# Residual summed in HBM ahead of the down projection, front loads reordered, and group magnitudes summed in four column quarters of TensorE

## The diff under test

Residual: y goes to a buffer in HBM, x is added to it there by eight transfers between loads of the up weights, and the down projection's residual tiles are read from that buffer, slice by slice. Front: the norm weight is loaded as one row and spread over the partitions by four matmuls with a column of ones; the tables for the rotation are loaded behind the qkv weights and scaled later; rounding of most qkv units is split in two passes that stand one slot apart, one slot earlier than before; the first V matmuls go two units at a time; some steps of the attention's end are reordered. Group sums: a part sum uses a 128 x 32 block of ones, and slab 4i + j of a unit is summed into partitions 32j to 32j + 31 of a bank; ScalarE copies the bank to SBUF; one fp32 matmul with a 0/1 matrix adds the four quarters and spreads each sum over its partitions. The part sum of a unit is issued in the middle of the unit two before it and the join ahead of the unit before it. The squares share one bank instead of two.

```diff
@@ -68,8 +68,10 @@
     idf_in = nc.dram_tensor("identf", [128, 128], F32, kind="ExternalInput").ap()
     quad_in = nc.dram_tensor("quad", [128, 128], BF16, kind="ExternalInput").ap()
     oct_in = nc.dram_tensor("oct", [128, 128], BF16, kind="ExternalInput").ap()
+    join4_in = nc.dram_tensor("join4", [128, 128], F32, kind="ExternalInput").ap()
+    join8_in = nc.dram_tensor("join8", [128, 128], F32, kind="ExternalInput").ap()
     out_hbm = nc.dram_tensor("out", [T, D], F32, kind="ExternalOutput").ap()
-    y1_hbm = nc.dram_tensor("y1_hbm", [T, D], F32, kind="Internal").ap()
+    x2_hbm = nc.dram_tensor("x2_hbm", [T, D], F32, kind="Internal").ap()
     xo1_hbm = nc.dram_tensor("xo1_hbm", [T, D], F32, kind="Internal").ap()
     st = ExitStack()
...
@@ -169,10 +171,10 @@
     def u_slot(n):
-        return 82 + n - 44 if n >= 44 else 2 * n - 6
+        return 81 + n - 44 if n >= 44 else 2 * n - 7
     def or_slot(k):
-        return 19 + 4 * k
+        return 20 + 4 * k
     def om_slot(i):
         return i * 10 // 12 if i < 12 else (11, 13, 15, 16)[i - 12]
...
@@ -305,6 +311,12 @@
     def cw(n):
         return 128 if n < NGU else 256
+    join4, join8 = identf, stats[:, 256:384]
+    part_g, part_p = PV(197.25, 128, 128, F32), stats[:, 0:256]
+    def part_of(n):
+        return part_g if n < NGU else part_p
     def kcu(n, ap):
         return ap.rearrange("p (k c) -> p k c", k=kw(n))
...
@@ -327,10 +339,10 @@
         def unit_at(i):
             return i + 8 if i < 40 else (i - 36 if i < 44 else (3 if i == 44 else i - 45))
+        e.dma_start(out=anw_row, in_=anw_in).then_inc(S("anw_ld"), 16)
         for t in range(2):
             e.dma_start(out=x_s[t], in_=x_in[t * 128:(t + 1) * 128, :]).then_inc(S("x_ld%d" % t), 16)
-        for dst, src in ((identb, idb_in), (identf, idf_in), (quad, quad_in), (octm, oct_in), (maskb, mask_in),
-                         (anw_s, anw_in)):
+        for dst, src in ((identb, idb_in), (identf, idf_in), (quad, quad_in), (octm, oct_in), (maskb, mask_in)):
             e.dma_start(out=dst, in_=src).then_inc(S("const_ld"), 16)
         for i in range(0, NQKV, 2):
             if i % 6 == 4 and i <= 34:
@@ -340,9 +352,8 @@
             if i >= 8:
                 e.wait_ge(S("mean_abs"), i - 7)
             e.dma_start(out=mring[i % 8], in_=wqkv_u[unit_at(i)]).then_inc(S("mean_ld%d" % (i % 8)), 16)
-            if i == 20:
-                for dst, src in ((cosS, cos_in), (sinS, sin_in)):
-                    e.dma_start(out=dst, in_=src).then_inc(S("rope_ld"), 16)
+        for dst, src in ((cosS, cos_in), (sinS, sin_in)):
+            e.dma_start(out=dst, in_=src).then_inc(S("rope_ld"), 16)
         for j, (_, kind, i) in enumerate(seq):
             if j >= 2:
                 _, k2, i2 = seq[j - 2]
...
@@ -391,21 +402,27 @@
             else:
                 e.wait_ge(S("up_mm"), up_o(n - 4, 1) + 1)
             e.dma_start(out=upr[n % 4], in_=wup_u[n]).then_inc(S("up_ld%d" % (n % 4)), 16)
-        e.wait_ge(S("y1_st"), 16 * NTC)
-        for j in range(32):
-            tc, w = j // 4, j % 4
-            e.wait_ge(S("dn_rnd"), j + 1)
-            e.dma_start(out=x2_row(tc)[:, w, :], in_=x_in[tc * 128:(tc + 1) * 128, w * 512:(w + 1) * 512]).then_inc(
-                S("xp_ld%d" % (j % 4)), 16)
-            if j >= 2:
-                residual_add(e, j - 2)
-        residual_add(e, 30)
-        residual_add(e, 31)
+            if n >= 8 and n % 4 == 0 and n < 8 + 4 * NTC:
+                t = (n - 8) // 4
+                e.wait_ge(S("y1_st"), 16 * NTC)
+                e.dma_start(out=x2_hbm[t * 128:(t + 1) * 128, :], in_=x_in[t * 128:(t + 1) * 128, :],
+                            accum_op=ALU.add, max_dma_last_dim=8192).then_inc(S("x2_add"), 16)
+        e.wait_ge(S("x2_add"), 16 * NTC)
+        for w in range(4):
+            if w:
+                e.wait_ge(S("dn_t"), 64 * (w - 1) + 8)
+            for tc in range(NTC):
+                e.wait_ge(S("dn_rnd"), 4 * tc + w + 1)
+                e.dma_start(out=x2_row(tc)[:, w, :],
+                            in_=x2_hbm[tc * 128:(tc + 1) * 128, w * 512:(w + 1) * 512]).then_inc(S("x2r_ld%d" % w), 16)
+        e.wait_ge(S("mx_bc"), 2)
+        e.dma_start(out=join4, in_=join4_in).then_inc(S("join_ld"), 16)
         for tc in range(NTC):
             e.wait_ge(S("dn_ev"), 24 + tc + 1)
             e.dma_start(out=xo1_hbm[tc * 128:(tc + 1) * 128, :].rearrange("p (w f) -> p w f", w=4),
                         in_=x2_row(tc)).then_inc(S("xo1_st"), 16)
         e.wait_ge(S("xo1_st"), 16 * NTC)
+        e.dma_start(out=join8, in_=join8_in).then_inc(S("join_ld"), 16)
         e.wait_ge(S("gu_mm"), 2 * NGU)
         for i in range(32):
             cg, tp = i // 4, i % 4
@@ -419,12 +436,6 @@
         for i in range(24, 32):
             store_out(e, i)
-    def residual_add(e, j):
-        tc, w = j // 4, j % 4
-        e.wait_ge(S("xp_ld%d" % (j % 4)), 16 * (j // 4 + 1))
-        e.dma_start(out=x2_row(tc)[:, w, :], in_=y1_hbm[tc * 128:(tc + 1) * 128, w * 512:(w + 1) * 512],
-                    accum_op=ALU.add).then_inc(S("x2r_ld%d" % w), 16)
     def store_out(e, i):
         cg, tp = i // 4, i % 4
         e.wait_ge(S("out_ev"), 2 * i + 2)
...
@@ -439,8 +450,12 @@
                 i = e.transpose(dst[:, j * 128:(j + 1) * 128], src[:, j * 128:(j + 1) * 128], identb)
             i.then_inc(sem, 1)
-        e.wait_ge(S("const_ld"), 96)
         e.wait_ge(S("ones"), 6)
+        e.wait_ge(S("anw_ld"), 16)
+        for w in range(4):
+            e.matmul(pm[w][:], ones128[0:1, :], anw_row[:, w * 512:(w + 1) * 512], start=True, stop=True).then_inc(
+                S("anw_bc"), 1)
+        e.wait_ge(S("const_ld"), 80)
         for t in range(NTC):
             e.wait_ge(S("ln_hb"), t + 1)
             for h in range(2):
...
@@ -503,13 +520,15 @@
         def turn_cq(t, h):
             e.wait_ge(S("cqb"), t + 1)
-            if t == 0:
-                e.wait_ge(S("at_ptc"), 28 + h)
+            if t == 0 and h == 0:
+                e.wait_ge(S("ctx_ev"), 28)
+            elif t == 0:
+                e.wait_ge(S("at_ptc"), 29)
             elif t == 1:
                 e.wait_ge(S("rp_m"), 63 + h)
             else:
                 e.wait_ge(S("cq_cp"), 2 * (t - 1) + h + 1)
-            turn(pmb[6 if t == 0 else 2 + h], cqb[cqb_of(t)][:, h * 1024:(h + 1) * 1024], 8, S("cq_tr"))
+            turn(pmb[7 - h if t == 0 else 2 + h], cqb[cqb_of(t)][:, h * 1024:(h + 1) * 1024], 8, S("cq_tr"))
         def turn_hn(t, h):
             e.wait_ge(S("hb16"), t + 1)
...
@@ -561,9 +580,15 @@
         for s in range(NQS):
             kind, a, th, j = chunk(s)
             at_start(s)
-            if kind == "v":
-                n = 12 * a + j
-                e.wait_ge(S("rnd"), rnd_n["u", n])
+            if kind == "v" and th == 0 and j < 2:
+                for kq in range(2):
+                    e.wait_ge(S("rnd"), rnd_n["u", 12 * a + kq])
+                    if kq:
+                        at_middle(s)
+                    for ti in (2 * j, 2 * j + 1):
+                        v_tile(s - j, a, th, kq, ti)
+            elif kind == "v":
+                e.wait_ge(S("rnd"), rnd_n["u", 12 * a + j])
                 for ti in range(4):
                     if ti == 2:
                         at_middle(s)
...
@@ -668,14 +693,30 @@
                 i = e.transpose(pzb[:, j * 128:(j + 1) * 128], zb16[:, (8 * h + j) * 128:(8 * h + j + 1) * 128], identb)
             i.then_inc(S("z_tr"), 1)
-        def group_sum(u):
+        def part_sum(u):
+            if u >= NTW:
+                return
             e.wait_ge(S("tw_abs"), u + 1)
-            b = 5 if u < NGU or u % 2 == 0 else 4
-            for k in range(kw(u)):
-                mm = e.matmul(pm[b][:, 0:cw(u)], quad if u < NGU else octm, kcu(u, wab[u % 2])[:, k, :],
-                              start=k == 0, stop=k == kw(u) - 1)
-            mm.then_inc(S("gs_mm"), 1)
+            if u:
+                e.wait_ge(S("gs_cp"), u)
+            block32 = (quad if u < NGU else octm).rearrange("p (g r) -> p g r", r=4)[:, :, 0]
+            for i in range(kw(u) // 4):
+                for j in range(4):
+                    mm = e.matmul(pm[5][32 * j:32 * j + 32, 0:cw(u)], block32, kcu(u, wab[u % 2])[:, 4 * i + j, :],
+                                  start=i == 0, stop=i == kw(u) // 4 - 1)
+            mm.then_inc(S("gs_pt"), 1)
+        def join_sum(u):
+            if u >= NTW:
+                return
+            if u in (0, NGU):
+                e.wait_ge(S("join_ld"), 16 if u == 0 else 32)
+            e.wait_ge(S("gs_cp"), u + 1)
+            if u:
+                e.wait_ge(S("tern"), u)
+            e.matmul(pm[6 if u < 3 else 7][:, 0:cw(u)], join4 if u < NGU else join8, part_of(u), start=True,
+                     stop=True).then_inc(S("gs_mm"), 1)
         for tc in range(NTC):
             e.wait_ge(S("dn_ev"), 16 + tc + 1 if tc < 4 else 24 + tc - 4 + 1)
...
@@ -715,17 +759,20 @@
```

(173 more changed lines are left out.)

8 lines of the change are left out of this document (4 added, 4 removed).

## The program it belongs to

```python
h = rmsnorm(layernorm(x), attn_norm_w)                      # D = 2048
qkv = bitlinear(h, qkv_w)       # rows of h to int8 steps, weights to {-1,0,1} by mean |w|
ctx = causal attention in 8 blocks of 256 positions, 16 heads of 128, after RoPE
x1 = y + bitlinear(ctx, o_w)                                # y = layernorm(x)
gate, val = split(rmsnorm(x1, ffn_norm_w) @ ffn_up_w.T)     # 2 x 4096
xo1 = x + x1 + bitlinear(silu(gate) * val, ffn_down_w)      # residual of the outer layer too

z = layernorm(xo1)
def ternary_quant(w_fp32, g=64):
    w = w_fp32.astype(jnp.bfloat16)
    w_g = w.reshape(-1, g)
    scale = jnp.clip(jnp.mean(jnp.abs(w_g), axis=-1, keepdims=True), 1e-08, None)
    q = jnp.clip(jnp.round(w_g / scale), -1, 1)
    return (q * scale).reshape(w.shape)
gate, up = split(z @ ternary_quant(w_gate_up).T)            # 2 x 8192
h = silu(gate) * up
out = xo1 + rms_norm(h) @ ternary_quant(w_proj).T
```

## Baseline

| what | value |
|---|---|
| time, median of 3 runs | 3090.91 us |
| time of the profiled execution | 3087.49 us, span 3085.9 us on core 1 |
| spans of the eight cores | 3075.3 to 3085.9 us |
| granted TensorE clock, all cores | 0.977 to 0.980 |
| busy on core 1: PE, DVE, ACT | 2765.0, 1700.3, 1554.9 us |
| slices of 77 us with PE under 0.8 busy | the first three (0.0, 0.0, 0.4) and two after the up projection (0.7, 0.3) |
| chain that ended last | PE 77%, DMA 12%, ACT 4%, DVE 3% |

### Its profile

The page is one execution under the profiler, slowest core; times in us unless marked ns, Lnnn a source line. Parts: engine busy times, 40 slices in busy tenths (PEclk is TensorE's granted clock), DMA queues, the critical chain, the costliest instruction groups (busy, mean ns, idle before and its releaser), DMA issues.

```text
span 3085.9 us, 45794 instructions; the slowest of 8 cores (3075.3 to 3085.9 us)
## 1 busy us (share of the span) xinstructions
PE 2765.0 (90%) x17190; PEld 1557.2 (50%) x17190; DVE 1700.3 (55%) x2343; ACT 1554.9 (50%) x1447; POOL 134.8 (4%) x205
## 2 busy tenths in 40 slices
PE   0048999998999999739999999999999999999999
PEld 0023444444444444314445555555555557888888
DVE  3556565665422222622456666666666666565565
ACT  4773667743222221535446666666666665444443
POOL 0000000000000000140000000000000000010000
PEclk9989999999999999879999999999999999999999
DMA  9976445415477766694433333333333334455552
GB/s 309 340 247 223 151 152 196 158 51 155 111 173 170 175 157 137 170 267 141 164 137 137 137 133 132 134 136 137 137 137 137 136 134 150 156 183 172 164 164 97
DMA packets 97129, 501.23 MB, mean 162 GB/s; under 512 B 10256, under 2 KB 26768, under 8 KB 47504
## 3 DMA queue, kind: packets, MB, share of 16 engines
q1 hardware_dynamic: 69632, 396.58, 37.3%
q0 software_dynamic: 23824, 76.56, 11.5%
q10 hardware_dynamic: 3456, 25.17, 2.4%
HBM read 506.66 MB, written 25.17 MB: 172 GB/s over the span
## 4 chain that ended last, share of the span: by engine, by line
PE 77%; DMA 12%; ACT 4%; DVE 3%; issue 3%; POOL 0%; SPq 0%; ACTq 0%; DVEq 0%; POOLq 0%
PE pall L711 29%; PE pall L622 14%; PE pall L748 14%; DMA arena<-wqkv_u 6%; PE pall L676 6%; PE pall L659 4%; DMA arena<-x 3%; PE pall L598 3%; PE pall L557 2%; DMA arena<-wo_u 2%; PE pall L687 1%; PE pall L581 1%; DVE arena L994 1%; ACT arena L823 1%; ACT arena L814 1%
## 5 line engine op out<-in xcount | busy, mean ns | idle before, releaser
L711 PE MATMUL pall<-arena 128*128 128x512 bf16 x4096 | 907.2, 380 | 0.2 <-issue 0.2
L988 DVE TENSOR_TENSOR arena<-arena 128x2048 bf16<-128x2048 bf16 (+3 forms) x736 | 828.4, 1133 | 77.8 <-DVE arena L988 33.5
L923 ACT ACTIVATE arena<-arena 128x2048 bf16<-128x2048 f32 x192 | 366.7, 1910 | 568.3 <-DVE arena L988 566.6
L711 PEld LDWEIGHTS pall<-arena 128*128 128x128 bf16 x4096 | 395.9, 98 | 454.8 <-issue 3.1
L748 PE MATMUL pall<-arena 128*128 128x256 bf16 x4096 | 459.1, 273 | 0.0
L622 PE MATMUL pall<-arena 128*128 128x512 bf16 x2048 | 444.4, 380 | 0.7 <-DVE arena L1061 0.7
L748 PEld LDWEIGHTS pall<-arena 128*128 128x128 bf16 x4096 | 401.6, 98 | 47.2
L928 ACT ACTIVATE arena<-arena 128x2048 bf16<-128x2048 f32 x192 | 366.5, 1909 | 48.5 <-PE pall L711 39.1
L988 DVE TENSOR_TENSOR arena<-arena,pall 128x512 f32<-128x512 f32 (+1 forms) x322 | 203.9, 682 | 323.3 <-PE pall L622 320.5
L622 PEld LDWEIGHTS pall<-arena 128*128 128x128 bf16 x2048 | 200.7, 98 | 242.9 <-issue 3.1
L985 DVE TENSOR_SCALAR arena<-pall 128x128 bf16<-128x128 f32 (+2 forms) x195 | 64.9, 333 | 419.5 <-PE pall L676 417.3
(11 more groups left out here) (107 smaller groups left out, 2014.5 us busy)
## 6 DMA issues: line engine op xcount, KB each, us to landing
arena<-wgu_u SPq DMA_DIRECT2D x128, 1024.0 KB, 4.9
arena<-wqkv_u SPq DMA_DIRECT2D x64, 1024.0 KB, 5.9
arena<-wdn_u SPq DMA_DIRECT2D x64, 1024.0 KB, 6.7
arena<-wpr_u SPq DMA_DIRECT2D x64, 1024.0 KB, 5.0
arena<-wo_u SPq DMA_DIRECT2D x32, 1024.0 KB, 5.7
arena<-wup_u POOLq DMA_DIRECT2D x64, 512.0 KB, 6.9
arena<-wqkv_u ACTq DMA_DIRECT2D x24, 1024.0 KB, 11.9
arena<-x SPq DMA_DIRECT2D x16, 1024.0 KB, 8.8
```

The costliest lines, as they stand in the source:

```text
L711: mm = e.matmul(pm[o % 5][:], kc(wqg[u % 3])[:, k, :], svq_t(k)[:, th * 512:(th + 1) * 512], start=k == 0, stop=k == KD - 1)
L923: e.activation(out=wab[u % 2], in_=stg[n % 2], func=AF.Abs).then_inc(S("tw_abs"), 1)
L988: return e.tensor_tensor(out=out, in0=a, in1=b, op=op)
```

## Measured

About level: a run takes 0.47% more time than it did.

The undisturbed executions took 3103.49 to 3105.84 us, against 3086.3 to 3091.74 us before; some executions of either kernel were disturbed by another state of the chip and are left out. The ratio is 1.0047, 95% interval 1.003 to 1.0065: slower by half a per cent, where 3008 us was forecast. The profiled execution took 3105.84 us, with a span of 3104.1 us on core 2.

The account below looks back on a forecast made before the run. Bounds: the residual at the turn, TensorE's issued instructions in gate-up and last projection, transfers in the front. Gains 46 + 35 + 6 + 6 = 93 us give 2998 us; 10 us held back makes 3008 us, between 2980 and 3045.

Parts of the forecast that it names:

- the front: Before the first V matmul, bound by transfers: one MB less for the norm weight and one MB of tables moved give 6 us.
- the residual: Turn from up to down projection: adding x to y in HBM earlier removes TensorE's whole 46.4 us wait.
- the group sums: Gate-up and last projection: sums four at once plus fp32 joins gain 35 us and 6 us.
- a ring of four buffers: Up projection: four weight buffers should hide the adding transfers in the up weights' queue; no cost counted.
- The quarters overlap: Part sums cost 0.40 us in gate-up, 0.32 in the projection; the other side, no overlap, ends at 3099 us.
- The join of gate-up: fp32 join scaled from four of 512 columns at 3.75 us: 0.23 us for 128 columns, 0.47 us for 256.
- The claim that ScalarE's part fits: ScalarE's extra copy and the longer chain from magnitudes to ternary weights fit in a unit's 7 us of matmuls.

## Review

### Why the prediction was wrong

The forecast was a gain of 83 us, to 3008 us; the kernel became 0.47% slower (interval 0.3 to 0.65%).

**The main cause was a part of the change that the forecast did not price: the new rounding schedule of the qkv and output weights.** The prediction's sum has terms for the front, the residual and the group sums. For the stage of V, Q, K and attention, between the front and the output projection, it has none: it put the new schedule there at nothing, without a reason. In fact that stage, from the first V matmul to the first output projection matmul, grew from 463.9 to 530.6 us on core 2, by 66.7 us. The schedule put alone into the kernel before lengthened the stage to 526.8 us and the whole by 2.05% (1.73 to 2.36%). Rounding a weight unit takes a first pass and a sign pass; issuing the sign pass in the slot (one of the 96 steps of this stage) of the first pass, with all the rest of the change kept, shortened the stage to 454.6 us and made the whole 1.87% faster than before (2.18 to 1.56%). With the V matmuls put back to one unit at a time the stage stayed at 528.3 us.

The mechanism is a ring of two load buffers that the sign pass frees. The split left the sign pass of the qkv units where it was and moved their first pass one slot ahead, and both passes over the output weights moved one slot later, the first to one slot behind the sign pass that frees its buffer instead of two. Counted over the schedule, 47 of the 53 loads that wait for a sign pass had two or three slots between the freeing of their buffer and their first pass before, and 16 of 54 after; with the sign pass in the slot of the first pass it is 48 of 54. VectorE's waits for these loads, in 290 to 660 us on core 2, rose from 63.3 to 122.3 us (for output weights from 31.2 to 84.8 us), and were 54.9 us with the sign pass moved. The row maxima of attention stand behind those waits on VectorE, and the sign passes behind attention's exponentials on ScalarE, so the waits close into a ring of 11.7 to 12.7 us a turn, of which the load is 4.8 to 5.9 us. Eight attention blocks, one a turn, took 71.5 us from the first start to the last before, 86.1 us after and 65.8 us with the sign pass moved. No engine's busy share tells this; TensorE's idle time in the stage rose from 39.6 to 96.2 us. That the holding of the buffer hurts, and not how late the qkv weights are ready, follows from their sign pass having the same slot in the kernel before as in the two slow versions (the changed kernel, and the kernel before with the schedule alone). The output weights are one slot later in both slow versions and in the fast one with the sign pass moved, so that alone does not make the loss; what it adds to a late sign pass stays open. A ring of three buffers was not tried.

**The residual: right in itself, its price elsewhere missed.** The prediction removed the whole wait for the first residual, 46.4 us on the core that it read and 43.5 us on core 2. The wait is gone, and the first three slices of the down projection took 46.6 us less on core 2: 43.5 us of waiting, and 3.0 us less busy time at a granted clock of 0.99 instead of 0.89. But the prediction also said that the adding transfers, which stand in the queue of the up weights, would hide behind a ring of four buffers. They did not: each 1 MB adding transfer took 24.8 us to land, the median up weight 13.2 us instead of 6.6, TensorE waited 11.8 us for up weights, and its busy time there rose by 6.0 us at a clock of 0.97 instead of 0.98. With the adding transfers left out, up projection and turn went back from 488.7 to 470.9 us, against 470.7 before. So 18 of the 46.6 us were given back. The run takes away the place in the queue and the memory traffic together; which of them delays the weights was not told apart. The Trainium skill, in "DMA: Bandwidth & Descriptors", under "Rules for kernel authors", advises to issue an accumulating transfer from GpSimd. The traces of both kernels agree as to who issued them, and here GpSimd's queue is also that of the up weights.

**The group sums: two thirds of the forecast in gate-up, nothing in the last projection.** The prediction counted 35 us for gate-up and 6 us for the last projection. The quarters overlap: a part sum cost 0.35 us where 0.40 (gate-up) and 0.32 us (last projection) were assumed, against 0.90 and 0.88 us for the whole sum before. The Trainium skill, in "TensorE: Matmul & The Clock Gate", under "Measured speedup vs the span model", gives a speedup of 2.38 for three column tiles of 512 columns. Here four tiles of 128 columns gave 0.90 / 0.35 = 2.6, and of 256 columns 0.88 / 0.35 = 2.5; no run here has three tiles or 512 columns. The join of gate-up was undersized: scaling from four fp32 matmuls of 512 columns gave 0.23 us for 128 columns and 0.47 us for 256, and TensorE's next matmul came 0.43 us later in either stage. A gate-up unit fell from 7.80 to 7.58 us, 0.22 us instead of the 0.27 assumed, and the stage took 22.7 us less instead of 35; 128 x 0.22 is 28 us, and where the other 5 us went was not read. In the last projection sum and join together cost 0.78 us, as assumed (0.79), but the 64 matmuls of a unit took 7.09 us instead of 6.98 us. So a unit stayed as it was, 7.87 against 7.86 us, instead of 0.09 us less; why its matmuls take longer is read from no run.

**The claim that ScalarE's part fits held in the steady state and failed at a seam.** The prediction said that ScalarE's extra copy fits in the 7 us of matmuls of a unit. In the middle of the first unit of the last projection and of its fourth, TensorE waited 5.7 and 5.6 us for magnitudes. The timeline of TensorE shows both:

```profile
2588.64 0.62 PE L706 MATMUL pall<-arena 128*32 128x256 bf16 x8 [5.73 <-ACT arena L980]
...
2622.33 0.63 PE L706 MATMUL pall<-arena 128*32 128x256 bf16 x8 [5.58 <-ACT arena L980]
```

ScalarE's timeline shows what stood ahead of the magnitudes (L980) the first time:

```profile
2579.08 0.60 ACT L1004 ACTIVATE pall<-arena 128x512 f32<-128x512 bf16 x1 [2.63 <-DVE arena L1056]
2580.64 0.60 ACT L1004 ACTIVATE pall<-arena 128x512 f32<-128x512 bf16 x1 [0.95 <-DVE arena L1056]
2585.96 0.60 ACT L1004 ACTIVATE pall<-arena 128x512 f32<-128x512 bf16 x1 [4.72 <-DVE arena L1056]
2586.50 1.89 ACT L980 ACTIVATE arena<-arena 128x2048 bf16<-128x2048 f32 x1
```

The last squares (L1004) share one PSUM bank since the joins took the other, so each waits for VectorE to add the one before it; the last square waited 4.72 us, because that addition stood behind VectorE's ternary weights (L1053 to L1056, 2580.46 to 2585.27). The second time ScalarE sat idle for 8.58 us until VectorE had copied the rows' sums of squares (2618.10), which stood behind the ternary weights of another unit, and the magnitudes came only after the rows' last scale:

```profile
2609.38 0.37 ACT L986 COPY arena<-pall 128x256 f32<-128x256 f32 x1 [4.13 <-PE pall L706]
2618.34 1.28 ACT L1041 ACT_TABLE_LOAD   x1 [8.58 <-DVE arena L1052]
2619.63 0.30 ACT L1041 ACTIVATE arena<-arena 128x8 f32<-128x8 f32 x1
2620.02 0.21 ACT L1043 ACTIVATE arena<-arena 128x8 f32<-128x8 f32 x1
2620.16 1.91 ACT L980 ACTIVATE arena<-arena 128x2048 bf16<-128x2048 f32 x1
```

The two waits are 11.3 us, where TensorE waited 2.0 us for magnitudes in this stage before. Behind the first, 32 matmuls took 6.0 us instead of 3.5 us, at a granted clock of 0.60 in 2588 to 2596 us. The last projection grew by 12.3 us in all; no run took these waits away, so this share of them is read from the trace. The front gained 3.4 us where 6 were forecast.

The 23.0 us on core 2 add up as 66.7 (rounding schedule) + 18.0 (adding transfers) + 12.3 (last projection) + 2.3 (output projection) - 46.6 - 22.7 - 3.6 (down and gate-up) - 3.4 (front).

### What to carry to other kernels

A two-pass step on a ring buffer has two times that count: when the first pass wants the data and when the last pass frees the buffer. Moving only the first of them ahead shortens the time left for the next load; price every line of a change that moves a pass by slots against the time of one load, 5 to 6 us for 1 MB here against a slot of about 4.8 us (463.9 us in 96 slots). And when transfers are moved out of one wait, look at what shares the queue and the memory in the place where they go.

### What the runs showed of the hardware

- A 1 MB transfer that adds from HBM to HBM took 24.8 us from issue to landing, in the median, beside up weights; the 1 MB store of a row tile to the same buffer took 5.3 us.
- A part sum of 16 matmuls of 128 columns and one of 8 matmuls of 256 columns, both in four column quarters, delayed the next matmul by the same 0.35 us, and fp32 joins of 128 and 256 columns by the same 0.43 us. Part of that is earned back after the join of 128 columns, where 16 matmuls took 3.33 us (1705.20 to 1708.53) and not 3.47 us; after the join of 256 columns 32 matmuls took 3.59 us (2706.61 to 2710.20), and 3.50 us ahead of it.
- TensorE's granted clock in the attention stage was lower where TensorE sat idle more: 0.95 with 39.6 us idle, 0.91 with 96.2 us, 0.95 again with 37.9 us once the sign pass was moved. It does not follow the sum of the idle time alone: with the schedule alone in the kernel before it was 0.90 with 83.5 us idle.
